# RWKV stages: the receptance product of the first half of the states moves from GpSimd to VectorE

**Profile.** How to read it: one execution, slowest core, us unless ns; L and a number is a source line. 1 busy time by engine, 2 the same in 40 slices (tenths; PEclk the granted TensorE clock), 3 DMA queues, 4 the chain that set the end, 5 groups by cost and what they waited for, 6 DMA issues and landing times.

```text
span 1908.3 us, 44551 instructions
## 1 busy us (share of the span) xinstructions
PE 1662.8 (87%) x16416; PEld 1465.2 (77%) x16416; DVE 1107.3 (58%) x2214; ACT 851.6 (45%) x2059; POOL 517.9 (27%) x484
## 2 busy tenths in 40 slices
PE   4999898989899998998889879889888879898988
PEld 3787787868788887887778778778777667686877
DVE  2957666584534243444765755755754656758385
ACT  2344333434354554554455445455554333343433
POOL 1525242430000000002432522522522314334151
PEclk9899898989999999998999989989999789898999
DMA  4000000000300000000200000000000000000000
GB/s 162 1 22 4 20 7 8 19 15 21 121 14 28 14 28 14 10 25 9 79 9 29 4 12 27 4 12 23 1 9 7 4 13 10 8 18 7 18 2 12
DMA packets 33317, 40.64 MB, mean 21 GB/s; under 512 B 7776, under 2 KB 32480, under 8 KB 32608
## 3 DMA queue, kind: packets, MB, share of 16 engines
q1 hardware_dynamic: 33120, 37.76, 6.0%
HBM read 29.36 MB, written 8.39 MB: 20 GB/s over the span
## 4 chain that ended last, share of the span: by engine, by line
PE 64%; DVE 13%; issue 12%; ACT 5%; POOL 4%; DMA 1%; DVEq 1%; SPq 0%; POOLq 0%; ACTq 0%
PE ps L702 60%; ACT arena L1062 3%; PE ps L1023 3%; DVE arena L1350 2%; POOL arena L1634 2%; DVE arena L1361 1%; POOL arena L1688 1%; DVE arena L1517 1%; DVE mx L1515 1%; DVE arena L1465 1%; ACT sq L1062 1%; DVE arena L1329 1%; PE ps L887 1%; DVE X L1427 1%; PE ps L723 1%
## 5 line engine op out<-in xcount | busy, mean ns | idle before, releaser
L702 PE MATMUL ps<-arena,wa 128*128 128x128 f32 (+3 forms) x3968 | 521.7, 292 | 22.1 <-ACT arena L1062 9.3
L702 PEld LDWEIGHTS ps<-arena,wa 128*128 128x128 f32 (+3 forms) x3968 | 476.6, 198 | 51.1 <-issue 15.1
L702 PE MATMUL ps<-arena,wb 128*128 128x128 f32 (+3 forms) x3584 | 473.2, 291 | 20.9 <-POOL arena L1649 6.2
L702 PEld LDWEIGHTS ps<-arena,wb 128*128 128x128 f32 (+3 forms) x3584 | 427.4, 197 | 51.2 <-issue 22.9
L1062 ACT ACTIVATE arena<-ps 128x256 f32<-128x256 f32 (+5 forms) x480 | 260.7, 558 | 402.8 <-PE ps L702 294.9
L1624 POOL TENSOR_TENSOR rs<-sd,cst 128x1 f32<-128x1 f32 x128 | 83.8, 655 | 1004.8 <-ACT sd L1062 1004.8
L1361 DVE TENSOR_TENSOR_SCAN arena<-arena 128x256 f32<-128x256 f32 x256 | 192.1, 750 | 8.8
L702 PE MATMUL ps<-arena 128*32 128x128 f32 (+2 forms) x3584 | 144.9, 300 | 17.2 <-issue 6.2
L702 PEld LDWEIGHTS ps<-arena 128*32 128x32 f32 (+1 forms) x3584 | 110.1, 145 | 42.5 <-issue 29.9
L1634 POOL TENSOR_TENSOR arena<-arena 128x256 f32<-128x256 f32 x160 | 131.1, 838 | 37.3 <-DVE arena L1329 34.4
L1062 ACT ACT_TABLE_LOAD x106 | 136.0, 1283 | 8.6 <-issue 3.6
(11 more groups left out here) (106 smaller groups left out, 2156.2 us busy)
## 6 DMA issues: line engine op xcount, KB each, us to landing
between<-X SPq DMA_DIRECT2D x48, 128.0 KB, 1.7
xin<-between SPq DMA_DIRECT2D x48, 128.0 KB, 2.0
wa<-in_dec SPq DMA_DIRECT2D x1, 4369.0 KB, 14.5
cin<-in_ctx SPq DMA_DIRECT2D x32, 128.0 KB, 2.7
wb<-in_perc SPq DMA_DIRECT2D x1, 3723.0 KB, 18.9
wa<-in_rwkv SPq DMA_DIRECT2D x1, 2672.0 KB, 9.6
wb<-in_rwkv SPq DMA_DIRECT2D x1, 2672.0 KB, 9.6
xin<-in_x SPq DMA_DIRECT2D x16, 128.0 KB, 2.0
```

The costliest lines, as they stand in the source:

```text
L702: return pe.matmul(o, lhsT, rhs, start=start, stop=stop, skip_group_check=True)
```

**Timings so far.**

| | before |
|---|---|
| median of 3 runs | 1906.73 us (1905.07 to 1909.92) |
| profiled execution, its own time | 1910.12 us |
| its span | 1908.3 us |
| TensorE matmul busy | 1662.8 us, 87% |
| VectorE busy | 1107.3 us, 58% |
| ScalarE busy | 851.6 us, 45% |
| GpSimd busy | 517.9 us, 27% |
| VectorE busy, 1430 to 1908 us (last RWKV stage) | 292.96 of 478 us |
| TensorE busy, same stretch | 412.34 of 478 us |
| GpSimd busy, same stretch | 155.48 of 478 us |
| shares of the chain that ended last | PE 64%, DVE 13%, issue 12%, ACT 5%, POOL 4% |

**Computes.**

```python
def step(s, rkvw):
    r_t, k_t, v_t, w_t = rkvw
    a = k_t[..., :, None] * v_t[..., None, :]
    out = jnp.einsum('bhi,bhij->bhj', r_t, u * a + s)
    s = a + w_t[..., :, None] * s
    return (s, out)
```

**Change tried.** VectorE now multiplies both halves, each right behind the last scan of that half; GpSimd's product and its wait are gone. The semaphore `r_state[0]` is counted by VectorE. The tables of turns, the yields, the order on TensorE and ScalarE and everything else stay.

```diff
                         if j == 3:
                             m.then_inc(q.scanned.sem, 1)
-                            if c == 1:
-                                dve.wait_ge(*q.scanned(h, 1))
-                                V.tensor_tensor(q.kv[1], q.kv[1], wide(q.rr[:, 1], S8), ALU.mult).then_inc(
-                                    q.r_state[1].sem, 1)
+                            dve.wait_ge(*q.scanned(h, c))
+                            V.tensor_tensor(q.kv[c], q.kv[c], wide(q.rr[:, c], S8), ALU.mult).then_inc(
+                                q.r_state[c].sem, 1)
                         if j % 2:
                             yield
...
                 G.tensor_tensor(q.ruk, q.rr, q.kk[h.loop], ALU.mult).then_inc(q.ruk_ready.sem, 1)
                 yield
                 yield
-                pool.wait_ge(*q.scanned(h, 0))
-                G.tensor_tensor(q.kv[0], q.kv[0], wide(q.rr[:, 0], S8), ALU.mult).then_inc(q.r_state[0].sem, 1)
                 yield
                 yield
```

More of the change, by code:

```diff
@@ L1605, in _ @@
                 for signal in (q.dve_took, q.x_ready, q.xout_ready, q.masks_ready, q.weighed, q.head_inverted, q.shifted,
-                               q.keys_masked, q.scanned, q.r_state[1], q.gated, q.max_ready,
+                               q.keys_masked, q.scanned, *q.r_state, q.gated, q.max_ready,
                                q.half_masked, q.s_sub):
@@ L1698, in _ @@
             for q in streams:
-                for signal in (q.xf_ready, q.v_low, q.inverted, q.ruk_ready, q.products, q.r_state[0], q.half_added):
+                for signal in (q.xf_ready, q.v_low, q.inverted, q.ruk_ready, q.products, q.half_added):
                     pool.sem_inc(signal.sem, signal.start)
```

**Effect.** Run time went up by 2.4%.

The changed kernel takes 1952.84 us (median of 4, 1947.92 to 1959.41) where the kernel before takes 1908.02 us (median of 4): ratio 1.0238, 95% interval 1.0203 to 1.0274. That is 45 us slower; 15 us slower was forecast, and 1952.84 us lies above the range.

The account below looks back on a forecast made before the run. VectorE was taken to bound some fifty microseconds of each RWKV round of about 109, TensorE's matmuls the rest. Added products cost 2.2 us a round, 18 us over eight, cut to 15 us for TensorE's backlog: 1921 us, range 1903 to 1934.

Parts of the forecast that it names:

- VectorE's load grows by 39.2 us: In the two RWKV stages, VectorE gains 32 products of 1.226 us each, 39.2 us in all.
- Up to 15 us of slow scans return, so the net is 24 us: VectorE scans slowed while GpSimd multiplies return at most 15 us, leaving 24 us net, or 3 us a round.
- Of four products a round, one costs 1.2 us, two about 0.5 and one nothing: 18 us, less 3 for the backlog: In each RWKV round, added VectorE products cost 2.2 us, 18 over eight rounds; TensorE's second-half backlog absorbs some, leaving 15 us.
- The reciprocal's wait takes 1.2 us a round: One product falls just ahead of the head norm's reciprocal, which TensorE awaits; about 1.2 us a round paid in full.
- The rival: GpSimd relieved of its product gives other streams time: If GpSimd's queue limits the dense part, a microsecond and a half a round returns: 1895 us; faster by over 0.3%: 0.14.

**Why the prediction missed.**

The direction was right and the size was a third: 1921 us were forecast (1903 to 1934), 15 us slower, and 1952.84 us came, 45 us slower. The main cause of the measured outcome is the 1.226 us that VectorE now spends on each of 32 more products, in the stretch of a round where VectorE hardly rests. Each moves the rest of VectorE's list by 1.26 us, 40 us in all, and most of that was paid. A lower TensorE clock behind longer waits adds a part. With the product of half 0 left out on both engines the kernel took 1.0003 times the time before (0.9973 to 1.0032), and with it on both engines 1.0242 times, as the changed kernel's 1.0238.

- *VectorE's load grows by 39.2 us.* Right: the 64 products take 1.226 us each, 78.5 us in all.
- *Up to 15 us of slow scans return, so the net is 24 us.* Wrong. All scans summed to 192.1 us before and 192.8 us after. They are slowed beside other GpSimd work too: with no half 0 product anywhere they still took 188.5 us. VectorE's busy time grew by 35.8 us.
- *Of four products a round, one costs 1.2 us, two about 0.5 and one nothing: 18 us, less 3 for the backlog.* This is the step that made most of the miss. In the third round of the first RWKV stage the dense part took 48.3 us instead of 41.1, so 7.3 us and not 2.2, and 5.0 of these are simply four products of 1.26 us each. None was free there: VectorE's own waits in that stretch were at most 0.63 us. The price had been read in the last stage and multiplied by eight rounds. In the profiled execution the last stage did grow by 8.8 us only, 2.2 us a round, but the first grew by 29.5 us, 7.4 a round. With the product on both engines it was 22.4 us in the first and 19.3 in the last, so the agreement of the last stage is partly luck.
- *The reciprocal's wait takes 1.2 us a round.* TensorE's wait for the reciprocal of the head norm grew by only 1.0 us over the whole span (21.8 to 22.8). The growth was in waits for the mixing (10.2 to 19.0 us), for the head norm's scaling (4.0 to 12.9 us) and for the sum into y (5.8 to 10.7 us). A queue that is late everywhere shows up at whichever reader comes next.
- *The clock.* It had no term in the sum, which was the second part of the miss. In the profiled pair TensorE's matmuls were the same in number and took 24.6 us longer, as the granted clock went from 0.936 to 0.921, 64 us more at the low level of 1.2 GHz. The Trainium skill, "TensorE: Matmul & The Clock Gate", section "HAM oscillation — how this bites in real kernels", puts the penalty at half the time at the low level; by that page the estimate is 32 us, and the trace has 24.6 us of longer matmuls, somewhat less. One pair of executions overstates it: the kernel without the product had matmuls 13.4 us longer than the kernel before, at the same time. How much of the 45 us the clock makes stays open. An estimate: over 36 runs of the kernel before, the time falls by 1.6 us for each 0.001 of mean clock, and with the product on both engines the mean clock was 0.9215 where the kernel before had 0.933 beside it, so some 18 of that kernel's 46 us go with the clock. Seven idle multiplications in TensorE's wait for the reciprocal of stream 1 brought the changed kernel from 1.0238 to 1.0109 and the kernel before from 1 to 0.9963. So the low clock costs time, but it lies behind that wait in both kernels.
- *The rival: GpSimd relieved of its product gives other streams time.* The mechanism was there and small. TensorE's waits for GpSimd's bonus product fell from 12.4 to 4.1 us over the span, but the time did not follow: with VectorE's load unchanged, leaving out GpSimd's product moved the kernel by 0.0003, and TensorE waited 13.7 us for VectorE's mixing there instead of 10.2.

Not settled: why the second half of the product's length seems to cost more than the first. With VectorE multiplying four of the eight columns the ratio was 1.0089 (1.0054 to 1.0124), 17 us for 17.9 us of VectorE busy time; the next 17.9 us cost 28 us, with intervals of some 7 us on each. The clock would explain it, but the mean clock was about as low with the half-length product (0.924) as with the full one (0.9225), so it doesn't by itself.

**What to carry to other kernels.**

Price work that moves to a shared in-order engine by the stretch in which it runs, and read that stretch in every stage that has it: an engine with 58% over the span was busy 39.34 of 42 us there, and each microsecond put into it cost about one, or somewhat more. Don't credit a gain from the engine that is relieved unless something waits last for it; here 2.36 us products on GpSimd cost nothing and 1.23 us products on VectorE cost 45 us. And where TensorE already waits between bursts, add a term for its clock: look at the granted clock right behind the waits that will grow.

**What the runs showed of the hardware.**

TensorE lost its full clock without one long pause. Ahead of one fall it had a single wait of 1.92 us and was busy 3.08 of 5 us; with 0.66 us of waiting and 4.34 of 5 us busy at the same place of the kernel before it kept it. Over the seven rounds that have this place, the clock fell close behind the wait in all seven of the changed kernel (1.92 to 2.01 us of waiting) and in one of the kernel before (0.66 to 0.73 us). Work of no use raised the clock and shortened the kernel, in both kernels (0.4% and 1.3%). The Trainium skill, "TensorE: Matmul & The Clock Gate", section "What's actually happening", says that the throttled state is the default and activity releases it; the traces agree, as sixteen matmuls behind the wait for the reciprocal went from 3.62 to 1.95 us in both kernels when the wait was filled, in part or in full.

The same kernel varies with it: of the 23 runs of the kernel before on one chip the fastest had 1900.02 us at clock 0.939 and the slowest 1925.86 us at 0.925.

Scans on VectorE, which read two SBUF tensors, took up to 1.33 us instead of 0.692 us beside GpSimd work, and not beside the long product (of half 0) alone: with that product gone the slowest still took 1.22 us, and one of 1.17 us began at 285.14 us of the changed kernel's trace, while GpSimd did mixing sums from 283.50 to 285.76 us and went on with its next work. In the changed kernel's trace all 47 scans above 0.75 us overlap a GpSimd instruction, and the 165 scans that overlap none took 0.695 us at most; in the kernel before it is 45 scans, and 0.694 us at most. The Trainium skill, "GPSIMD Engine Reference", section "Specifications", has the SBUF interfaces shared with VectorE, with contention for instructions with two SBUF inputs. The traces agree: the products of key and value, which read one operand from PSUM, took 401 ns on average and 422 ns at most in both kernels.
